# Weight splits and router logits moved under attention on GpSimd, expert weights by plain loads, list rows by VectorE alone

## The edit

GpSimd now makes all the splits, those of layer 0's MLP and of both weights of the four experts, during attention of layer 0: 30 pieces, each loaded, split in two operations and stored to HBM, five after the loads of each group of heads from the third on. The later stages load finished parts. During attention of layer 1 GpSimd multiplies each of 16 tiles of X and 4 tiles of the projection weights with the router's four rows and sums over the 288 columns by halving; the sums become four more columns of X and of the projection, so that the projection's result carries the raw logits, and the transposes, copies and logit products of routing are gone. VectorE finishes the logits and forms the list rows with two operations per tile, between the steps of the choice. Four slots instead of three hold gathered rows, the additions of one block no longer wait for each other, and blocks of the MLP run into each other with the update of a block's output put after the next block's second hidden tile.

```diff
...
+            raw_loads, outs = [0], [0, 0]
+
+            def load_piece(n):
+                M, idx, e, kind, k = splits[n]
+                if n:
+                    pool.wait_ge(piece_split, n)
+                if kind == 2:
+                    src = M.w2[e].rearrange("(f p) n -> p f n", p=P)[:, KC * k:KC * (k + 1), :]
+                    nc.gpsimd.dma_start(raw[:, 0:KC * C].rearrange("p (f n) -> p f n", f=KC), src).then_inc(raw_in, 16)
+                elif k < FULL:
+                    nc.gpsimd.dma_start(raw[:], M.w1[e, k * P:(k + 1) * P]).then_inc(raw_in, 16)
+                else:
+                    for m in range(len(PARTS)):
+                        nc.gpsimd.dma_start(raw[m * REST:(m + 1) * REST], M.w1[e, FULL * P:C]).then_inc(raw_in, 16)
+                raw_loads[0] += len(PARTS) if kind == 1 and k == FULL else 1
+
+            def split_piece(n):
+                M, idx, e, kind, k = splits[n]
+                strips = kind == 1 and k == FULL
+                r, width = (STACK if strips else P), (FF if kind == 1 else KC * C)
+                w, done = wparts[n % 2], piece_out[n % 2]
+                pool.wait_ge(raw_in, 16 * raw_loads[0])
+                if n >= 2:
+                    pool.wait_ge(done, 16 * outs[n % 2])
+                nc.gpsimd.tensor_copy(w[0:r, 0, 0:width], raw[0:r, 0:width]).then_inc(hi_split, 1)
+                pool.wait_ge(hi_split, n + 1)
+                at, lo = (W_LO, 0) if strips else (slice(0, P), 1)
+                nc.gpsimd.tensor_tensor(w[at, lo, 0:width], raw[at, 0:width], w[at, 0, 0:width].bitcast(F32), ALU.subtract
+                                        ).then_inc(piece_split, 1)
+                if n + 1 < len(splits):
+                    load_piece(n + 1)
+                pool.wait_ge(piece_split, n + 1)
+                if strips:
+                    nc.gpsimd.dma_start(T.w1_scr[idx, 0:STACK, STK], w[0:STACK, 0, :].bitcast(F32)).then_inc(done, 16)
+                elif kind == 1:
+                    nc.gpsimd.dma_start(T.w1_scr[idx, :, HI + k], w[:, 0, :].bitcast(F32)).then_inc(done, 16)
+                    nc.gpsimd.dma_start(T.w1_scr[idx, :, LO + k], w[:, 1, :].bitcast(F32)).then_inc(done, 16)
+                else:
+                    nc.gpsimd.dma_start(T.w2_scr[idx, :, :, KC * k:KC * (k + 1), :],
+                                        w[:, :, 0:width].rearrange("p a (f n) -> p a f n", f=KC).bitcast(F32)
+                                        ).then_inc(done, 16)
+                outs[n % 2] += 2 if kind == 1 and not strips else 1
+
+            router = Steps(router_steps)
...
+            def router_rows():
+
+                pool.wait_ge(gate_in, 16)
+                last = []
+                for b in range(B):
+                    row_of = T.mrow[:, 1, b, :].rearrange("p (c o) -> p c o", o=1).broadcast_to([P, C, E])
+                    at = router(nc.gpsimd.tensor_tensor(G[:, b], wgate[:], row_of, ALU.mult))
+                    pool.wait_ge(router_steps, at)
+                    router_sum(G[:, b], None, T.route[:, 0, b, :])
+                    row_of = T.mrow[:, 0, b, :].rearrange("p (c o) -> p c o", o=1).broadcast_to([P, C, E])
+                    router_sum(wgate[:], row_of, T.route[:, 1, b, :])
+
+            def router_sum(rows, values, out):
+
+                if values is None:
+                    at = router(nc.gpsimd.tensor_copy(prod[:], rows))
+                else:
+                    at = router(nc.gpsimd.tensor_tensor(prod[:], rows, values, ALU.mult))
+                n = C
+                while n > 1:
+                    half = n // 2
+                    pool.wait_ge(router_steps, at)
+                    at = router(nc.gpsimd.tensor_tensor(prod[:, 0:half, :], prod[:, 0:half, :], prod[:, half:2 * half, :],
+                                                        ALU.add))
+                    if n % 2:
+                        pool.wait_ge(router_steps, at)
+                        at = router(nc.gpsimd.tensor_tensor(prod[:, 0, :], prod[:, 0, :], prod[:, n - 1, :], ALU.add))
+                    n = half
+                pool.wait_ge(router_steps, at)
+                at = router(nc.gpsimd.tensor_copy(out, prod[:, 0, :]))
+                pool.wait_ge(router_steps, at)
+
+            def router_columns(n):
+
+                if n == 0:
+                    router_rows()
+                    pool.wait_ge(wp_gated, B)
+                if n < TILES:
+                    b, ap = n * P // SEQ, T.X[:, n, :]
+                else:
+                    b, ap = (n - TILES) // GPB, T.wp[:, (n - TILES) // GPB, (n - TILES) % GPB, :]
+                values = ap[:, 0:C].rearrange("p (c o) -> p c o", o=1).broadcast_to([P, C, E])
+                router_sum(G[:, b], values, ap[:, C:CE])
+
+            side = len(splits) if splits else TILES + B * GPB
+            per_group = -(-side // (GROUPS - SLOTS + 1))
+
+            def side_work(g):
...
+                for n in range((g - SLOTS + 1) * per_group, min((g - SLOTS + 2) * per_group, side)):
+                    if splits:
+                        split_piece(n)
+                    else:
+                        router_columns(n)
+
+            if splits:
+                load_piece(0)
+            else:
+                nc.gpsimd.dma_start(wgate[:].rearrange("p c e -> p (c e)"), row(W.w_gate.rearrange("c e -> (c e)"), P)
+                                    ).then_inc(gate_in, 16)
...
+                if g >= SLOTS - 1:
+                    side_work(g)
...
-            load_expert(sp, S, W, 0, 0)
-            load_biases(sp, W, 0, T.b1[0], T.b2[0], bias_in)
-            sp.wait_ge(bias_in, 32)
-
-        @block.gpsimd
-        def _(pool):
-            pool.sem_inc(S.w1_split, 1)
-            pool.sem_inc(S.w2_split, 1)
-            split_expert(nc, pool, S, T.w1[0], T.w2[0], 0)
+            sp.dma_start(T.w1[:, 0:STK, :].bitcast(F32), T.w1_scr[E, :, 0:STK, :]).then_inc(weights_in, 16)
+            sp.dma_start(T.w1[0:STACK, STK, :].bitcast(F32), T.w1_scr[E, 0:STACK, STK, :]).then_inc(weights_in, 16)
+            sp.dma_start(T.w2[:].bitcast(F32), T.w2_scr[E]).then_inc(weights_in, 16)
+            sp.dma_start(T.b1[:], W.b1[0].rearrange("(f p) -> p f", p=P), allow_slow_non_contiguous=True
+                         ).then_inc(weights_in, 16)
+            sp.dma_start(T.b2[:], row(W.b2[0], P)).then_inc(weights_in, 16)
+            sp.wait_ge(weights_in, 80)
...
-                nc.gpsimd.tensor_copy(w[0:r, 0, :], f32[0:r]).then_inc(next_hi, 1)
-                pool.wait_ge(next_hi, n + 1)
-                at, lo = (slice(0, P), 1) if k < FULL else (W_LO, 0)
-                nc.gpsimd.tensor_tensor(w[at, lo, :], f32[at], w[at, 0, :].bitcast(F32), ALU.subtract
-                                        ).then_inc(next_split, 1)
...
+            for k in range(NBLK * NF):
+                i, f = divmod(k, NF)
+                dve.wait_ge(gelu_ready, k + 1)
+                if k >= RING:
+                    dve.wait_ge(used, k - RING + 1)
+                nc.vector.tensor_copy(hp[k % RING][:, 0, :], g32[k % RING][:]).then_inc(hi_ready, 1)
+                dve.wait_ge(hi_ready, k + 1)
+                nc.vector.tensor_tensor(hp[k % RING][:, 1, :], g32[k % RING][:], hp[k % RING][:, 0, :].bitcast(F32),
+                                        ALU.subtract).then_inc(parts_ready, 1)
+                if i and f == 1:
+                    gated(i - 1)
+                if i and f == 2:
+                    add(i - 1)
...
+            def scale_rows(i, tiles):
+                j0, n = ROUTED[i]
                 b = j0 * P // SEQ
-
-                def finish(t):
-                    dve.wait_ge(xc_ready, j0 + t + 1)
-                    nc.vector.scalar_tensor_tensor(out=HR[:, i % 2, t, 0:C], in0=xc[:, t % 2, :], scalar=rstd[:, t:t + 1],
-                                                   in1=T.mrow[:, 0, b, :], op0=ALU.mult, op1=ALU.add).then_inc(h_ready, 1)
-
-                for t in range(n):
+                tiles = [t for t in tiles if t < n]
+                for t in tiles:
                     if j0 + t >= 2:
-                        dve.wait_ge(h_ready, j0 + t - 1)
-                    nc.vector.scalar_tensor_tensor(out=xc[:, t % 2, :], in0=T.X[:, j0 + t, :], scalar=mv[:, t, 0:1],
+                        dve.wait_ge(scaled, j0 + t - 1)
+                    nc.vector.scalar_tensor_tensor(out=xn[:, t % 2, :], in0=T.X[:, j0 + t, 0:C], scalar=mv[:, t, 0:1],
                                                    in1=T.mrow[:, 1, b, :], op0=ALU.subtract, op1=ALU.mult
-                                                   ).then_inc(xc_ready, 1)
-                    if t:
-                        finish(t - 1)
-                finish(n - 1)
+                                                   ).then_inc(xn_ready, 1)
+                for t in tiles:
+                    dve.wait_ge(xn_ready, j0 + t + 1)
```

(139 more changed lines are left out.)

425 lines of the change are left out of this document (135 added, 290 removed).

## What the kernel has to compute

```python
# x: (2, 1024, 288); 16 heads of 18; hidden width 1152; both layers modulated by silu(cond) @ W_ada + b_ada
h = modulate(layernorm(x), shift_msa, scale_msa)
x = x + gate_msa * (softmax(q k^T / sqrt(18)) v @ W_proj + b_proj)         # both layers
h = modulate(layernorm(x), shift_mlp, scale_mlp)
x = x + gate_mlp * (gelu(h @ W_fc1 + b_fc1) @ W_fc2 + b_fc2)               # layer 0
gates = softmax(top_2(h @ w_gate))                                         # layer 1, 4 experts
x = x + gate_mlp * sum over the 2 experts e of gates[e] * (gelu(h @ w1[e] + b1[e]) @ w2[e] + b2[e])
```

## Baseline

| | before |
|---|---|
| median of three runs | 1669.97 us (1665.96 to 1670.43) |
| the profiled execution | 1672.97 us, span 1671.2 us |
| granted TensorE clock, mean | 0.908 of full speed |
| TensorE matmul busy | 1433.0 us (86%) |
| VectorE busy | 1140.1 us (68%) |
| ScalarE busy | 797.2 us (48%) |
| GpSimd busy | 414.6 us (25%) |

### Profiler output for the unedited kernel

One profiled execution on the slowest core, in us unless ns is written; L12 is line 12 of the kernel. 1 busy time (PEld: TensorE's weight loads), 2 busy tenths in 40 slices (PEclk: granted clock), 3 DMA queues, 4 the chain that ended last, 5 costly groups with the idle time before them and its releaser, 6 DMA issues. The chain is left out here.

```text
span 1671.2 us, 25303 instructions
## 1 busy us (share of the span) xinstructions
PE 1433.0 (86%) x8801; PEld 911.0 (55%) x8801; DVE 1140.1 (68%) x1859; ACT 797.2 (48%) x1554; POOL 414.6 (25%) x485
## 2 busy tenths in 40 slices
PE   4788999999998798697999999997875977999994
PEld 2563333333335587665333333332664876888984
DVE  3648999999945568665899999993543753555653
ACT  0442777777782421252477777777121212222221
POOL 0126321222004227105422222000244341111111
PEclk7895999999999899897699999999865988999997
DMA  6275222222002497037422222000424545665663
GB/s 182 74 201 84 38 37 36 37 45 45 3 3 75 129 298 274 12 118 178 69 45 45 45 45 37 11 3 8 137 101 154 181 125 171 194 206 174 191 206 84
DMA packets 90478, 171.27 MB, mean 102 GB/s; under 512 B 35718, under 2 KB 62280, under 8 KB 87884
## 3 DMA queue, kind: packets, MB, share of 16 engines
q1 hardware_dynamic: 65116, 125.69, 23.6%
q0 software_dynamic: 25248, 44.10, 14.6%
HBM read 114.90 MB, written 55.90 MB: 102 GB/s over the span
## 5 line engine op out<-in xcount | busy, mean ns | idle before, releaser
L822 DVE TENSOR_REDUCE att_neg_max<-att_for_max 128x1 f32<-128x1024 f32 x512 | 601.1, 1219 | 69.6 <-PE att_for_max L897 65.9
L807 ACT ACTIVATE att_probs<-att_scores 128x512 f32<-128x512 f32 x1002 | 522.9, 605 | 208.9 <-PE att_scores L936 208.5
L947 PE MATMUL att_out<-att_probs,V 128*32 128x512 f32 x2048 | 275.4, 610 | 3.9 <-ACT att_probs L807 2.0
L936 PE MATMUL att_scores<-att_QS,att_KS 56*128 56x512 f32 x618 | 226.7, 452 | 18.2 <-ACT att_probs L807 16.1
L897 PE MATMUL att_for_max<-att_KS,att_QS 54*128 54x512 f32 x640 | 241.6, 462 | 0.0
L1883 ACT ACTIVATE experts_gelu<-experts_proj,experts_b 128x256 f32<-128x256 f32 x171 | 81.2, 475 | 266.9 <-PE experts_proj L1983 248.3
L1983 PE MATMUL experts_proj<-experts_x_parts,w_parts 128*128 128x256 f32 (+1 forms) x1197 | 181.1, 293 | 20.8 <-issue 19.4
L936 PEld LDWEIGHTS att_scores<-att_QS,att_KS 56*128 56x128 f32 x618 | 101.1, 184 | 174.2 <-ACT att_probs L807 140.5
L897 PE MATMUL att_for_max<-KS,QS 54*128 54x512 f32 x384 | 165.1, 533 | 17.1 <-PEq L118 8.8
L1983 PEld LDWEIGHTS experts_proj<-experts_x_parts,w_parts 128*128 128x128 f32 (+1 forms) x1197 | 163.4, 198 | 28.2 <-issue 28.0
L1659 DVE CAST perts_hidden_parts<-experts_gelu 128x256 fp32r<-128x256 f32 x171 | 57.6, 337 | 156.8 <-ACT experts_gelu L1883 156.1
(11 more groups left out here) (216 smaller groups left out, 1929.7 us busy)
## 6 DMA issues: line engine op xcount, KB each, us to landing
w_parts<-w_parts SPq DMA_DIRECT2D x19, 2304.0 KB, 9.6
qk_halves<-qkv_qk_parts SPq DMA_DIRECT2D x40, 288.0 KB
slot_rows<-mlp_blank_rows SPq DMA_DIRECT2D x1, 10290.0 KB, 40.5
w_parts<-mlp_next_w_parts SPq DMA_DIRECT2D x16, 576.0 KB, 4.2
att_QS<-qk_halves POOLq DMA_DIRECT2D x120, 72.0 KB, 4.2
att_KS<-qk_halves POOLq DMA_DIRECT2D x60, 144.0 KB, 4.6
w_parts<-w_parts SPq DMA_DIRECT2D x19, 432.0 KB, 10.8
experts_rows<-slot_rows SPq DMA_DIRECT2D x19, 294.0 KB, 2.9
```

The costliest lines, as they stand in the source:

```text
L807: nc.scalar.activation(PR[st % 2][:, j, :], score_bank(st, n), ACT.Exp, scale=SCALE).then_inc(exp_done, 1)
L822: nc.vector.tensor_reduce(negm[half][:, c:c + 1], psM[ring % 2][:].rearrange("p a n -> p (a n)"), AX_X, ALU.max, negate=True).then_inc(rin ...
L936: nc.tensor.matmul(score_bank(st, n), KS[g % SLOTS][rows, p, k * P:(k + 1) * P], QS[g % SLOTS][rows, half, p, :], start=True, stop=True).t ...
L947: last = nc.tensor.matmul(psO[32 * j:32 * j + 32, :], T.V[:, g, k, 32 * j:32 * j + 32], PR[st % 2][:, j, :], start=(k == 0), stop=(k == KT ...
```

## Forecast, written ahead of the run

Attention was taken as bound by TensorE (191.5 of 200 us), VectorE close behind at 183.7. Gains of 18 (routing), 38 (experts) and 10 (MLP) less 8 for collisions made 58 us: 1612 us, between 1575 and 1650.

## Measured

Faster: a run takes 2.5% less time than it did.

The changed kernel takes 1628.0 us (median of four runs, 1621.9 to 1631.9), the kernel before 1670.2 us beside it: ratio 0.9748, 95% interval 0.971 to 0.9786. The profiled spans are 1630.2 and 1671.2 us.

| stretch | before | after | difference |
|---|---|---|---|
| to attention, layer 0 | 126.8 | 125.5 | -1.3 |
| attention, layer 0 | 384.8 | 426.2 | +41.4 |
| projection, layer 0 | 56.0 | 54.6 | -1.4 |
| MLP | 128.3 | 118.0 | -10.3 |
| q, k, v of layer 1 | 85.1 | 85.5 | +0.4 |

The account below looks back on a forecast made before the run.

Parts of the forecast that it names:

- 66 us of gains and 8 of loss: Whole kernel: gains of 18 in routing, 38 in experts and 10 in the MLP, less 8 for collisions in both attentions.
- Attention: the step that failed: Both attentions: TensorE stays the bound if GpSimd's new work gets out of the way; 8 us lost to collisions.
- the 270 us of six groups: Attention of layer 0: time for GpSimd's 30 pieces, at most 125 us, claimed to fit even with 6 us waiting per piece.
- The way to the other side that had been named: Attention: GpSimd slows VectorE's maxima by a quarter, VectorE some 80 us ahead of TensorE, about 1695 us; slower: chance 0.06.
- The wait on the splits of the second weights and on held-back rows: Experts' stage: removing this wait of TensorE takes 19 blocks from 364 to some 323 us, gaining 38 with the start included.
- the later pace: Experts' stage: pace of the kernel before after 1400 us, about 17 us a block, assumed for all 19 blocks.
- Routing: First projection to first expert product: VectorE's chain of about 75 us, plus 9 and 15, makes 99 instead of 117; gain 18.
- the 9 us for a first projection: Routing: a first projection of 9 us counted ahead of VectorE's chain of about 75 us.
- The MLP: MLP of layer 0: VectorE's 1216 ns subtraction freed of GpSimd's splits, and blocks joined; gain 10 us.

## Afterwards

### Why the prediction came near, and where it was wrong

**The outcome.** The kernel went from 1670.2 to 1628.0 us because the stretches outside attention became 102 us shorter, most of it (58.0) in the experts' stage, where TensorE no longer waits for weight splits and held-back loads, while attention grew by 61 us. 1612 us had been forecast from 66 us of gains and 8 of loss. The direction and the range held, but both sums were too small, by 36 and 53 us, and their errors largely cancelled: that 1612 lies so near to 1628 is luck.

**Attention: the step that failed.** It was argued that GpSimd's new work fits beside attention because its time is short enough, with 8 us for collisions; 61 us were lost. The sum behind it does not come out: 30 pieces of 4.15 us with 6 us of waiting each are 305 us, and not within the 270 us of six groups. As measured, five pieces took 40.2 us and the issues of a group's loads 10.5 us, 50.7 us from one group's loads to the next, where a group of heads had taken 44.1 us. In layer 1 the router's constants and the first four columns put the loads of the fourth group off from 75.0 to 108.7 us after the stage's start. And the held operations of VectorE were not counted at all. Three costs were found, the first two by taking them away:

- *Late loads.* GpSimd issues the loads of the next group, in order, behind its side work. When they were late, TensorE's waits for the small transfers of maxima and inverse sums rose from 1.7 to 28 us in both layers together, and from 0.8 to 8.8 us in layer 1, which has no pieces; before the longest of them, 4.3 us, SyncE had sent out the rows of maxima in the midst of a late group's loads. With side work dealt out so that the loads went out on time, attention took 397.3 instead of 405.3 us in layer 1, where these waits fell to 0.8 us, and 409.5 instead of 426.2 us in layer 0. In layer 0 fewer pieces then stood beside each of the first groups as well, so those 16.7 us are not of late loads alone.
- *Held small operations.* A cast and a subtraction of 16 elements on VectorE waited for GpSimd's operations to end (up to 3.9 us instead of 0.17), with VectorE's reductions and then TensorE behind them. With both written as reduces as well, attention took 395.1 and 385.0 us: 14.4 and 12.3 us less, and none of layer 1's loss is left. These figures hold for loads on time, where the cast took 566 ns in layer 0 and 854 ns in layer 1 in the mean; in the changed kernel itself it took 239 and 597 ns, so in layer 0 the hold had little part in the 41 us lost there.
- *Transfers.* What is left in layer 0, 10.3 us, goes with 9.2 us of waits for the maxima's rows while the pieces are loaded and stored. Layer 1, without pieces, had 0.8 us of these waits. That the pieces' transfers cause them is argued and not shown, as no run took the transfers away from this last kernel.

The waits cost more than their length. In layer 0 of the changed kernel TensorE's busy time for the same products grew from 358.0 to 379.3 us; the granted clock of the stage was 0.88, where it had been 0.95.

**The way to the other side that had been named**, GpSimd slowing VectorE's maxima as it slowed the MLP's subtraction, did not happen: the reductions took 1219 ns before and after. It was near the mark all the same, for what GpSimd held were the cast and the two-input subtraction of the inverse sums between them, with all their operands in SBUF. The cast and the subtraction of the maxima, which read a tile in PSUM, kept their 270 and 279 ns. The Trainium skill, "SBUF — State Buffer", section "Who interferes with whom", says that casts in a two-port mode contend with GpSimd for a shared pair of ports, that operations with two inputs in SBUF contend with those of its operations that read SBUF, and that on trn2 a tensor_reduce never does. The traces here agree: cast 854 ns and subtraction 812 ns in the mean where they were held, every small reduce at 170 to 186 ns, and the reductions for the maxima at 1219 ns.

**Experts: right cause, two thirds of the gain.** The wait on the splits of the second weights and on held-back rows was named and sized at 38 us; the stretch gained 58.0. The kernel before with these splits alone taken out of its last stage had an experts' stretch of 332.7 instead of 365.0 us, so they were worth 32.3 us. The step that failed was to take the later pace, read as about 17 us a block with TensorE busy for 93.1 of 100 us, as that of the changed stage. In that trace the last 13 blocks took 17.9 us each, and this pace was itself a wait: SyncE stood at the additions before it could load the next weights. With three slots and additions one by one put back alone, the changed kernel took 332.8 instead of 307.0 us for this stretch and 1658.9 us in all. With four slots, and additions that wait by blocks, a block takes 16.1 us and TensorE is busy for 100.0 of 100 us.

**Routing** was forecast to fall from 117 to 99 us and fell to 89.5. The mechanism, a chain on VectorE with the logits ready in the projection, is what the trace shows; the groups of four took 15 to 16 us from one choice to the next, the groups of two 13, and the tables and first rows behind them 15, all near the forecast. The step that missed is the 9 us for a first projection ahead of the chain: it ran within the first group's time, and from its start to the last choice 74 us passed, where 84 had been added up. No run took the logits or the forming of the rows by themselves.

**The MLP** was forecast to gain 10 us and gained 10.3; VectorE's subtraction in it fell from 1216 to 693 ns when GpSimd's splits left the stage. No run parts that from the joined blocks.

### What to carry to other kernels

An idle engine is not free to take work: ask what its queue issues for others, and put side work where those issues stay on time. Before giving GpSimd long operations, look for small copies and two-input operations on VectorE's critical queue; a reduce over one element made the same copy without being held. And a steady 93% can hide a wait in a loading queue: look at what stands ahead of the next load.

### What the runs showed of the hardware that was not expected

A cast of 128x16 elements, 174 ns alone, lasted 3.90 us across three of GpSimd's load issues (0.58 us each) and a product of 2.24 us, longer than any one of these, and ended with the product. When that cast was replaced by a reduce, which took 170 ns, the subtraction behind it took the hold over: 175 ns became 812 ns in the mean.
